# Expert outputs with slots on partitions, regrouped through DRAM, in a vision tower with a mixture of experts

**Trace summary.** The page is one execution under the profiler, slowest core; times in us unless marked ns, Lnnn a source line. Parts: engine busy times, 40 slices in busy tenths (PEclk is TensorE's granted clock), DMA queues, the critical chain, the costliest instruction groups (busy, mean ns, idle before and its releaser), DMA issues.

```text
span 742.4 us, 15843 instructions
## 1 busy us (share of the span) xinstructions
PE 670.8 (90%) x5229; PEld 621.7 (84%) x5229; DVE 490.4 (66%) x1590; ACT 382.3 (52%) x793; POOL 294.0 (40%) x217
## 2 busy tenths in 40 slices
PE   2888899999999999999999999999998576189998
PEld 2778799999999999999999999999987455078877
DVE  3585676858677685868668586866776467851156
ACT  2354555555556555555655555565343454673443
POOL 2002644654546564453656445365300344340000
PEclk9799999999999999999999999999999998689999
DMA  9854072442516244251715335170022007400012
GB/s 251 246 163 126 1 205 69 134 124 75 156 42 198 55 143 118 80 143 55 198 39 158 101 97 137 61 198 9 1 74 56 21 16 209 132 1 1 0 48 81
DMA packets 56649, 74.67 MB, mean 101 GB/s; under 512 B 5203, under 2 KB 54055, under 8 KB 56615
## 3 DMA queue, kind: packets, MB, share of 16 engines
q1 hardware_dynamic: 55239, 72.80, 34.9%
q10 hardware_dynamic: 1376, 1.42, 0.7%
HBM read 69.34 MB, written 4.85 MB: 100 GB/s over the span
## 4 chain that ended last, share of the span: by engine, by line
PE 83%; DVE 10%; ACT 2%; DMA 2%; issue 1%; POOL 1%; ACTq 0%; DVEq 0%; POOLq 0%; SPq 0%
PE ps L824 30%; PE ps L983 9%; PE ps L1013 9%; PE ps L975 5%; PE ps L1262 4%; PE ps L865 3%; PE ps L889 2%; PE ps L1305 2%; PE ps L850 2%; PE ps L878 2%; PE ps L1274 2%; PE ps L1180 2%; PE ps L900 2%; PE ps L1286 1%; DMA w_conv<-in_conv_w 1%
## 5 line engine op out<-in xcount | busy, mean ns | idle before, releaser
L467 POOL TENSOR_TENSOR x_lo<-x_raw,x_hi 128x1512 fp32r<-128x1512 f32 (+1 forms) x43 | 149.9, 3486 | 264.9 <-DVE patch L1514 107.3
L824 PE MATMUL ps<-x_hi,w_hi 128*128 128x378 f32 (+1 forms) x564 | 177.7, 359 | 6.2 <-DVE x_hi L1368 3.3
L824 PE MATMUL ps<-x_lo,w_hi 128*128 128x378 f32 (+1 forms) x376 | 129.4, 344 | 0.0
L824 PE MATMUL ps<-x_hi,w_lo 128*128 128x378 f32 (+1 forms) x376 | 129.2, 344 | 0.0
L824 PEld LDWEIGHTS ps<-x_hi,w_hi 128*128 128x128 f32 x564 | 104.5, 192 | 8.5 <-DVE x_hi L1368 3.9
L1610 DVE BATCH_NORM_STATS2 stats<-tok 126x6 f32<-126x256 f32 x160 | 63.1, 420 | 50.5 <-ACT tok L619 50.5
L983 PE MATMUL ps<-qk,pe_t 128*126 128x112 f32 x640 | 82.4, 271 | 0.0
L1013 PE MATMUL ps<-spread,tok 126*128 126x112 f32 (+1 forms) x640 | 77.7, 276 | 2.8 <-DVE spread L1668 2.8
L1013 PEld LDWEIGHTS ps<-spread,tok 126*128 126x128 f32 x640 | 73.8, 192 | 5.8 <-DVE spread L1668 5.6
L983 PEld LDWEIGHTS ps<-qk,pe_t 128*126 128x126 f32 x640 | 76.7, 190 | 0.0
L563 ACT ACTIVATE pe_t<-ps 128x378 f32<-128x378 f32 (+1 forms) x96 | 46.2, 482 | 59.0 <-PE ps L824 59.0
(11 more groups left out here) (295 smaller groups left out, 1219.7 us busy)
## 6 DMA issues: line engine op xcount, KB each, us to landing
x_raw<-in_x SPq DMA_DIRECT2D x32, 756.0 KB
x_raw<-in_x SPq DMA_DIRECT2D x16, 792.0 KB
x_raw<-in_x SPq DMA_DIRECT2D x64, 94.5 KB
x_raw<-in_x SPq DMA_DIRECT2D x32, 112.2 KB
x_raw<-in_x SPq DMA_DIRECT2D x32, 99.0 KB
h_rows<-tower_rows SPq DMA_DIRECT2D x18, 127.0 KB
out_rows<-y_rows SPq DMA_DIRECT2D x18, 126.0 KB
tower_rows<-patch SPq DMA_DIRECT2D x16, 129.0 KB
```

Of the source, the lines that this page charges most:

```text
L467: pool.tensor_tensor(x_lo[:, 0:KFULL, c:c + n], x_raw[:, 0:KFULL, c:c + n], x_hi[:, 0:KFULL, c:c + n].bitcast(F32), ALU.subtract).then_inc ...
L824: mm = pe.matmul(ps[:, m, 0:w], wt[:, k, P * m:P * m + P], xt[:, k, c:c + w], start=(i == 0), stop=(i == NPR - 1))
```

**Timings so far.**

- runs, us: 747.77 median (743.91 to 748.78)
- profiled execution, us: 743.89, its span 742.4
- PE busy: 670.8 us, 90%
- DVE / ACT / POOL busy: 490.4 / 382.3 / 294.0 us
- chain that ended last, by engine: PE 83%, DVE 10%, ACT 2%, DMA 2%
- mean DMA rate: 101 GB/s

**Computes.**

```python
# B = 128 images, T = 18 rows, C = 256, E = 16 experts, cap = 2 slots, H = 128
g = jnp.einsum('btc,ce->bte', x, w_router)
gate_probs = jax.nn.softmax(g, axis=-1)
top_k_probs, positions, indices, expert_inputs = jax.vmap(lambda xb, pb: _dispatch(xb, pb, cap))(x, gate_probs)
expert_inputs = jnp.swapaxes(expert_inputs, 0, 1).reshape(E, B * cap, C)
gg = jnp.einsum('enc,ech->enh', expert_inputs, w_gate)
h = jnp.einsum('enc,ech->enh', expert_inputs, w_fc)
h = jax.nn.silu(gg) * h
o = jnp.einsum('enh,ehc->enc', h, w_proj)
expert_outputs = jnp.swapaxes(o.reshape(E, B, cap, C), 0, 1)
y = jax.vmap(_collect)(expert_outputs, indices, positions, top_k_probs)   # out = x_in + y
```

**Modification.** The down products swap their operands, so that the expert's slots come out on partitions: 128 slots by 256 channels, twice. They are written to a DRAM tensor by expert and read back by group, 14 partitions per expert and 18 groups, into two tiles that hold all groups; the 4 slots of the last group come by eight small reads. Slots are packed to 256 per expert. The reads of the first eight experts start at expert 10, because their tile lies over the inputs of the first ten experts. Combination matrices are made beside the experts, turned after the last of them, and kept for all groups. PSUM and the output rows have four buffers in the last stage.

```diff
-SLOTS = NT * TS
+SLOTS = IMGS * CAP
+LASTS = SLOTS - (NT - 1) * TS
+O_FREE = -(-NT * C // (2 * SLOTS))
...
+            def experts_out(e):
+                sp.wait_ge(down_moved, e + 1)
+                sp.dma_start(expert_rows[e, :, :].rearrange("(q p) c -> p q c", p=P), o_sb[:, e % 2, :, :])\
+                    .then_inc(o_out[e % 2], 16)
+
+            def experts_back(e):
+
+                sp.wait_ge(o_out[e % 2], 16 * (e // 2 + 1))
+                p = TS * (e % 8)
+                sp.dma_start(o_turned[e // 8][p:p + TS, 0:NT - 1, :],
+                             expert_rows[e, 0:SLOTS - LASTS, :].rearrange("(t s) c -> s t c", s=TS)).then_inc(o_in, 16)
+
+            def last_back(half):
+                sp.wait_ge(o_cleared, 2)
+                for i in range(LASTS):
+                    sp.dma_start(o_turned[half][i:EH:TS, NT - 1, :], expert_rows[8 * half:8 * half + 8, SLOTS - LASTS + i, :])\
+                        .then_inc(o_last_in, 16)
+
+            for e in range(E):
+                experts_out(e)
+                if e > 8:
+                    experts_back(e - 1)
+                if O_FREE <= e < O_FREE + 4:
+
+                    sp.wait_ge(up_done, O_FREE)
+                    experts_back(2 * (e - O_FREE))
+                    experts_back(2 * (e - O_FREE) + 1)
+            experts_back(E - 1)
+            last_back(0)
+            last_back(1)
...
                 act.wait_ge(down_done, e + 1)
-                for m in range(2):
-                    act.activation(xb[:, m, :, e, :],
-                                   ps[:, 4 + 2 * (e % 2) + m, 0:SLOTS].rearrange("p (t s) -> p t s", t=NT), ACT.Copy)\
-                        .then_inc(down_moved, 1)
...
+                if e >= 2:
+                    act.wait_ge(o_out[e % 2], 16 * (e // 2))
+                act.activation(o_sb[:, e % 2, :, :], ps[:, 4 + e % 2, :].rearrange("p (q c) -> p q c", q=2), ACT.Copy)\
+                    .then_inc(down_moved, 1)
+            for t in range(1, NT, 2):
+                act.wait_ge(comb_turned, t + 1)
+                act.activation(comb_t[0:EH, t, :, :], ps[0:EH, t % 4, 0:C].rearrange("p (k r) -> p k r", k=2)[:, :, 0:R],
+                               ACT.Copy).then_inc(comb_moved[1], 1)
...
-                        last = pe.matmul(ps[:, 2 * (e % 2) + i, 0:SLOTS], w[:, e, m, :], xb[:, m, :, e, :],
+                        last = pe.matmul(ps[:, 2 * (e % 2) + i, 0:SLOTS], w[:, e, m, :], xb[:, e, m, :],
...
-                    pe.wait_ge(down_moved, 2 * e - 2)
-                for m in range(2):
-                    last = pe.matmul(ps[:, 4 + 2 * (e % 2) + m, 0:SLOTS], w_proj[:, e, P * m:P * m + P],
-                                     hid[:, e % 2, 1, :], start=True, stop=True)
+                    pe.wait_ge(down_moved, e - 1)
+                for q in range(2):
+                    last = pe.matmul(ps[:, 4 + e % 2, C * q:C * q + C], hid[:, e % 2, 1, P * q:P * q + P],
+                                     w_proj[:, e, :], start=True, stop=True)
                 last.then_inc(down_done, 1)
...
-            def turn_outs(t):
...
+            for t in range(NT):
+                pe.wait_ge(comb_made, t + 1)
+                if t < 4:
+                    pe.wait_ge(hid_done, E)
+                else:
+                    pe.wait_ge(comb_moved[t % 2], t // 2 - 1)
                 for half in range(2):
+                    last = pe.transpose(ps[0:EH, t % 4, P * half:P * half + R], comb[0:R, t, 8 * half:8 * half + 8, :, :],
+                                        ident[0:R, 0:R])
+                last.then_inc(comb_turned, 1)
+            pe.wait_ge(down_moved, E)
+            pe.wait_ge(o_in, 16 * E)
+            for t in range(NT):
+                pe.wait_ge(comb_moved[t % 2], t // 2 + 1)
+                if t == NT - 1:
+                    pe.wait_ge(o_last_in, 2 * LASTS * 16)
+                if t >= 4:
+                    pe.wait_ge(y_made, t - 3)
                 for half in range(2):
+                    last = pe.matmul(ps[0:R, 4 + t % 4, 0:C], comb_t[0:EH, t, half, :], o_turned[half][0:EH, t, :],
+                                     start=(half == 0), stop=(half == 1))
                 last.then_inc(y_done, 1)
...
+                per_slot(comb, give, e, comb_made)
+            for t in range(E, NT):
+                per_slot(comb, give, t, comb_made)
```

More of the change, by code:

```diff
@@ L88, in tower @@
         scratch = nc.dram_tensor("tower_rows", [IMGS * TOK, CW], F32, kind="Internal").ap()
+        expert_rows = nc.dram_tensor("expert_rows", [E, SLOTS, C], F32, kind="Internal").ap()
         scratch_img = scratch.rearrange("(b t) c -> b t c", t=TOK)
@@ L144, in tower @@
         h_rows = sb("h_rows", [P, NT, HW])
+        with ExitStack() as stack:
+            comb_t = sb("comb_t", [P, NT, 2, R])
+        stack = ctx
         n_rows = sb("n_rows", [P, NT, HW])
@@ L156, in tower @@
         w_proj = sb("w_proj", [P, E, C])
-        n_lo = sb("n_lo", [P, LO_SLOTS, C], F32R)
+        with ExitStack() as stack:
+            n_lo = sb("n_lo", [P, LO_SLOTS, C], F32R)
         with ExitStack() as stack:
@@ L167, in tower @@
         CLASS = 2 * HEADS * P + NG * HEADS * GI + 2 * CW + 2 * P + 2 * GI + 6
-        o_rows = sb("o_rows", [P, 2, 2, C])
+        comb = sb("comb", [P, NT, E, TI, CAP])
+        o_sb = sb("o_sb", [P, 2, 2, C])
         hid = sb("hid", [P, 2, 2, SLOTS])
[L170 to L174, removed]
+        y_rows = sb("y_rows", [P, 4, C])
+        LATE_ROWS = NT * ES + 4 * C + 4 * SLOTS + 4 * C
+        ROWS = (NT * 2 * HW + 6 * (R + E) + 4 * R + 12 + NT * 13 + E * C + LATE_ROWS)
         assert max(ROWS, ROWS - LATE_ROWS + CLASS) < IMAGES, (ROWS, CLASS, IMAGES)
@@ L219, in tower @@
         w_fc = sb("w_fc", [P, E, 2, H])
-        xb = sb("xb", [P, 2, NT, E, TS])
+        with ExitStack() as stack:
+            o_first = sb("o_first", [P, NT, C])
+        stack = ctx
+        xb = sb("xb", [P, E, 2, SLOTS])
+        with ExitStack() as stack:
+            o_second = sb("o_second", [P, NT, C])
+        stack = ctx
+        o_turned = (o_first, o_second)
         n_hi = sb("n_hi", [P, NT, C], F32R)
@@ L272, in tower @@
         down_done, down_moved = sem("down_done"), sem("down_moved")
-        comb_made, outs_turned, comb_moved = sem("comb_made"), sem("outs_turned"), sem("comb_moved")
-        outs_moved, y_done, y_made = sem("outs_moved"), sem("y_done"), sem("y_made")
-        out_sem = [sem("out_even"), sem("out_odd")]
+        comb_made, comb_turned = sem("comb_made"), sem("comb_turned")
+        comb_moved = [sem("even_comb_moved"), sem("odd_comb_moved")]
+        o_out = [sem("even_o_out"), sem("odd_o_out")]
+        o_in, o_last_in, o_cleared = sem("o_in"), sem("o_last_in"), sem("o_cleared")
+        y_done, y_made = sem("y_done"), sem("y_made")
+        out_sem = [sem(f"out_{i}") for i in range(4)]
         block = ctx.enter_context(nc.Block())
@@ L422, in _ @@
                 n = R if t < NT - 1 else LASTR
-                sp.dma_start(out[t * R:t * R + n, :], y_rows[0:n, t % 2, :]).then_inc(out_sem[t % 2], 16)
-            sp.wait_ge(out_sem[0], 16 * ((NT + 1) // 2))
-            sp.wait_ge(out_sem[1], 16 * (NT // 2))
+                sp.dma_start(out[t * R:t * R + n, :], y_rows[0:n, t % 4, :]).then_inc(out_sem[t % 4], 16)
+            for i in range(4):
+                sp.wait_ge(out_sem[i], 16 * len(range(i, NT, 4)))
         @block.gpsimd
@@ L527, in _ @@
                                    ALU.subtract).then_inc(rows_split, 1)
+            pool.wait_ge(disp_done, NT)
+            pool.memset(o_second[:, NT - 1, :], 0.0).then_inc(o_cleared, 1)
+            pool.wait_ge(up_done, O_FREE)
+            pool.memset(o_first[:, NT - 1, :], 0.0).then_inc(o_cleared, 1)
         @block.scalar
@@ L782, in _ @@
                 act.wait_ge(disp_done, t + 1)
-                act.activation(xb[:, :, t, :, :], ps[:, t % 4, 0:2 * ES].rearrange("p (m e s) -> p m e s", m=2, e=E),
+                n = TS if t < NT - 1 else LASTS
+                act.activation(xb[:, :, :, TS * t:TS * t + n].rearrange("p e m s -> p m e s"),
+                               ps[:, t % 4, 0:2 * ES].rearrange("p (m e s) -> p m e s", m=2, e=E)[:, :, :, 0:n],
                                ACT.Copy).then_inc(disp_moved, 1)
@@ L1276, in _ @@
                 last.then_inc(down_done, 1)
-            def turn_outs(t):
[L1280 to L1283, removed]
-                for half in range(2):
[L1285 to L1290, removed]
-                for half in range(2):
-                    last = pe.transpose(ps[0:EH, 2 + t % 2, P * half:P * half + R],
-                                        comb[0:R, t % 2, 8 * half:8 * half + 8, :, :], ident[0:R, 0:R])
-                last.then_inc(outs_turned, 1)
@@ L1296, in _ @@
[L1296 to L1306, removed]
+            for t in range(NT):
[4 more added lines that the diff above has]
+                    pe.wait_ge(comb_moved[t % 2], t // 2 - 1)
+                for half in range(2):
```

(21 more changed lines are left out.)

**After the run.** Run time went up by 2.4%.

The changed kernel takes 763.68 us (median of 4 runs, 760.65 to 767.52) against 746.1 us before (4 runs now, one more than the forecast started from), a ratio of 1.0239 with a 95% interval of 1.019 to 1.0287: slower, by about 17.6 us. The profiled execution took 764.93 us, with a span of 763.2 us. 742.5 us had been forecast, with a range of 736 to 748.

The account below looks back on a forecast made before the run. TensorE was taken to bound both changed stages; savings of 8.4, 1.6 and 4.2 us against 8.3 us of added wait and 1 us of slow start summed to -4.9 us. Forecast 742.5 us, range 736 to 748.

Parts of the forecast that it names:

- the turns of expert outputs that vanish: On TensorE, in the sequence groups: nineteen output turns of 0.44 us each removed from the chain, 8.4 us saved.
- the ten columns fewer: In the experts' gate, up and down products: 10 of 266 columns removed from each, 16 x 0.10 = 1.6 us saved.
- The 4.2 us of combination turns: Nineteen turns of 0.22 us moved to right after the last down product, where TensorE must wait anyway.
- The output stores: In the output stage: one store per 0.87 us, about 148 GB/s with four buffers, should keep up.
- the DMA engines' full rate: Some 300 GB/s, from the output stage's 81 GB/s at a share of 0.27; three reads and a write take 3.5 us.
- a queue of 1.7 us at the end: Reads of eight early experts start only from expert 10, three reads and a write per 2.6 us; the queue adds 1.7 us.
- a wait of 9 us before the last products: TensorE's added wait after the last down product: 9 us, of which 0.7 us, the last copy, stood there before.
- the slow start: Last products after TensorE idles some 4 us: 1 us added, as an earlier idle stretch came with granted clock 0.50.
- The round trip of the last expert: After the last expert: PSUM copy of 0.7 us, 256 KB write and 252 KB read, about 3.3 us each: 7.3 us.
- the sum of -4.9: Whole kernel's change in time: -8.4 - 1.6 - 4.2 + 8.3 + 1 = -4.9 us.
- The strongest other side: Read queue holds back writes over two experts' time, copies and TensorE stall, half-clock start: about 756 us; slower by over 1%: 0.12.

**Why the prediction was wrong.**

**The main cause.** The kernel became slower because the reads back from DRAM run at about 95 GB/s, each into 14 neighbouring partitions, and because half of them cannot start before expert 10. Sixteen reads of 252 KB need some 44 us, from 697 us to the start of the last products at 741.5, while the experts from there on offer only about 13 us of work. With the same reads, bytes and order, but the 14 partitions spread in steps of 8, the kernel took 751.6 us instead of 763.7; with the rows in DRAM laid together for each partition instead, it stayed at 765.3 us (one run); with the reads left out it took 734.2 us. With the reads to neighbours started at expert 1 it took 746.2 us, with both changes 744.7 us. The kernel before took 744.3 us beside all of these but the last, and 746.6 us beside that one. The reads' length and their late start overlap as causes. Take the last stages as the time from the first operation on the router's logits to the end: 106.1 us before, 124.4 us in the changed kernel. Spreading the partitions removes 14.5 us of them, starting early 19.1, both 23.3, and dropping the reads 29.4.

**What the forecast had right.** It gave 8.4 us for the turns of expert outputs that vanish and 1.6 us for the ten columns fewer. Without the reads, where the combination turns stand in the open (4.7 us), the last stages are 11.1 us shorter than before, about what these terms say. An expert takes 1.73 + 0.86 us against 1.79 + 0.90. The 4.2 us of combination turns did run inside a wait, though not where the forecast had them: only ten of 38 followed the last down product at once, and the other 28 stood behind ScalarE's last copies. The output stores did keep up, one per 0.87 us: VectorE's idle time before its output rows is all put down to TensorE.

**The step that failed.** The forecast took the DMA engines' full rate as some 300 GB/s, from the output stores. So it gave three reads and a store 3.5 us, a queue of 1.7 us at the end, and a wait of 9 us before the last products. Measured, three reads and a store need about 8 us. The 300 GB/s belong to stores out of 126 partitions; the reads go into 14, and none of the rows that the forecast went by had such a transfer. The experts began at 668.17 us, and unhindered they take 42.0 us, as without the reads (664.74 to 706.75), so they would have ended at 710.2. From there to the last products at 741.55 it is 31.4 us, not 9: this term was 22.4 us too small. In the profiles the last stages grew by 18.3 us where the sum had them 4.9 us shorter, 23.2 us apart. The 22.4 us, and 1.8 us more in the slow start below, make 24.2; the rest of the sum came out about 1 us better than forecast. The round trip of the last expert, 7.3 us within the 9, was a smaller miss: even with spread and early reads the last products started 8.5 us behind the beginning of the last copy. (From the 747.8 us it started from, the sum of -4.9 gives 742.9; 742.5 was stated.)

**The strongest other side.** The forecast named one way to a slower kernel, at about 756 us: stores held back by more than two experts' time, the copies and TensorE stalled, a last round trip and a half-clock start. These things happened: two stores landed after 8.4 and 14.6 us, more than two experts' 5.2. The time was 7.7 us longer than that; the forecast shows no working for its 756, so the difference cannot be split.

**The clock.** One microsecond was set aside for a slow start of the last products after the idle wait. They took 19.2 us against 16.4 us without the wait, so 2.8 us. The 28 late turns took 6.0 us, against 3.6 at full clock with the early reads. The granted clock had fallen to 0.50, the lower of the two levels, 1.2 GHz, by 713 us, after TensorE had been idle for 2.7 us ahead of the last down product, and it stayed there through the 12.1 us of idle time behind the held store. It was full again at 733 to 735 us and back at 0.50 from 737 us on, in the wait ahead of the last products. Waiting for the reads brings this loss of clock with it: without them the granted clock was 1.00 in every window from 660 to 724 us.

**Why the choice of partitions matters.** The Trainium skill, page "SBUF — State Buffer", section "Door 1: The DMA port swizzle", says that DMA bandwidth depends on how many of 16 ports the partitions reach, that four neighbouring partitions (and those 32 further on) share one, and that a port is good for 27.2 GB/s. By that rule every block of 14 neighbours in these reads touches four ports, with four partitions on the fullest: 4 x 18 KB through it would be an estimate of 2.7 us, and a step of 8 touches eight ports with two partitions at most, an estimate of 1.35 us. The runs agree with the first: 2.6 to 2.8 us for a read into neighbours. For the spread reads they show only 4.8 us for three of them and a store, where three by the estimate are 4.1 us. The runs themselves show that the choice of the 14 partitions sets the rate; that ports are the mechanism is the page's, and no run here isolates it.

**What to carry to other kernels.**

Before a transfer's time is put into a sum, compare its shape with that of the row which the rate comes from: how many partitions it touches on the SBUF side and which, not only its bytes. When a block of few partitions must be filled, spread them and let the consumer's order of the contraction absorb it; here this alone took 12 us off (763.7 to 751.6), or 10 when each kernel is set against the kernel before as measured beside it. A tile that waits for memory to come free should hold what is produced last: exchanging two tiles took 17 us off (763.7 to 746.2), or 16 counted the second way, without changing how any transfer is shaped. Even with both, the detour through DRAM left this kernel level with the one before.

**What the runs showed of the hardware that was not expected.**

- A busy share of 1.00 is no measure of rate: the engines carried 136 to 142 GB/s at 0.99 to 1.00 with reads into 14 neighbouring partitions, 238 at 1.00 with the 14 spread in steps of 8, and 98 at a share of 0.28 with stores from 128 partitions.
- Stores from 128 partitions took almost nothing from the rate of reads into 14 neighbours: 196 GB/s with one of each per 2.59 us, about 140 with three reads to a store. The stores themselves landed later, after 4.4 us in the median against 2.3.
- Rows of 1 KB at a pitch of 14 KB or runs of 18 KB made a difference of only 2.5 us in the last stages, in one run, where the destination was 14 neighbours, with 3807 packets fewer.
- Issuing a read cost the SyncE queue about 0.8 us with the partitions in steps of 8, against 0.31 to 0.41 with neighbours.
